# An eight-core vision tower in fp32: other tails and openings of the FFN stages, and a reworked scan stage

## The chip, the cores and the metric

The program runs on 8 cores of one Trainium2 chip. Cores 2i and 2i + 1 work on the same image of a batch of four. The metric is the device time in microseconds of the slowest core. Three runs of the kernel before took 663.68, 646.69 and 646.86 us; the median is 646.86. Names of engines are those of the profile: PE is TensorE, DVE VectorE, ACT ScalarE, POOL GpSimd, SP SyncE.

## The reference, cut to what matters

```python
h = layernorm(patchify(x) @ W) * gamma            # 256 patches and a class token, 256 wide
# layer 0: gated linear attention, 16 heads; FFN: one shared unit and 8 routed experts (1024 hidden), top 2
h = h + attn0(layernorm(h));  h = h + sum_e cw[:, e] * (silu(x @ w1[e]) @ w2[e])
# layer 1: attention; FFN of 16 gated experts (256 hidden), 4 of them, out of 2 of 4 groups
h = h + attn1(norm(h));  h = h + sum_e we[:, e] * ((silu(x @ W1[e].T) * (x @ W3[e].T)) @ W2[e].T)
# layer 2: attention; FFN of 32 gated experts (128 hidden) and 8 that return x, top 6
h = h + attn2(norm(h));  h = h + moe2(norm(h))
# layer 3: state space (512 inner, 16 states, A = -exp(A_log)), run over the sequence
x, z = split(norm(h) @ W_in);  u = silu(x);  delta = softplus(u @ W_delta + b_delta)
state_t = exp(delta_t * A) * state_{t-1} + delta_t * B_t * u_t
y_t = sum_n C_t[n] * state_t[:, n] + D_param * u_t
h = h + (y * silu(z)) @ W_out
# FFN of 8 experts (1024 hidden), top 1;  the output is the tower's tokens in fp32
```

## The kernel before, in words

Every core holds all T = 258 columns of its image (feature on the partitions, two blocks of 128) and goes through the stages a0, f0, a1, f1, a2, f2, a3, f3 one after the other; only a3's outputs and f3 are cut to the 130 columns that the core owns (OWN). Both cores of a pair thus do the same work until a3. Which half a core owns is data (the constant `first`): a3 exchanges the first and the second half of the columns with predicated copies, so that the own columns always lie in the same place (`own`).

The order of the work is written out by hand. Each stage has one function for each engine (`a0_pe`, `a0_dve`, ...), which issues instructions in program order with `wait_ge` on semaphores; nothing is scheduled by a tool. SyncE loads weights in a fixed list of loads into a ring of eight 1 MB slots.

**Precision.** Weights and activations of a0, f0, f1 and f2 are split into a high part (ScalarE copies, `high_up`, `high_dn`, L786, L799) and a low part (VectorE subtracts, `low_up`, `low_dn`, L792, L805); a product is then three matmuls (`split3`, L272). f3 and a3 are not split.

**a0** goes through eight pairs of heads. Per pair n TensorE issues `mix(n)` (L436 to L441, waits for `pair_added`), scores of n + 1, `output(n)` (L449) and the projection of n + 2; VectorE masks the scores, adds the output into HT (`add(n)`, L603) and prepares pair n + 2. In pairs 4 to 7 each splits one of four pieces of f0's first up weights.

**f0** is a plain FFN: unit u has four groups of hidden columns and an output; TensorE does the hidden part of unit u + 1 ahead of the outputs of unit u. VectorE takes the high part of the hidden values (L1215), then splits a piece of the next up weights (L792), one of the down weights (L805) and the low part of the hidden values (L1226), with steps of the routing between. The routing weights are turned to rows by TensorE (`turn`, L717) and multiply the outputs (L1195).

**f1 and f2** are gated FFNs of 16 and 32 small units. In step s TensorE does the hidden groups of unit s and the output of unit s - lag. Weights are split ahead of use: up by `ahead` units, down so that the piece of unit s - lag + lead is made in step s, into five buffers in f1 and eleven in f2. The product of gate and up (L1046, L1048) is multiplied with rows of routing weights (L1030), copied to a high part (ScalarE, L1014) and a low part (VectorE, L1034). Steps after the last unit, in which only outputs are left, are the tail.

**a3** projects u and z, then delta; the scans run in STEPS = 32 steps, 8 (PAIRS) in each of four blocks of 128 channels, a step being two states of the 16 in a block. For a step TensorE spreads delta·B·u over the partitions (`inputs`, L1823), ScalarE makes exp(delta·A) (L1903, buffers dA3), VectorE scans (L1970, buffers hb3), GpSimd multiplies with C (L2029, L2033) and adds the two states in even steps (L2031), and TensorE adds the steps into y's bank (`total`, L1833). C's columns are made by `rows_of_c` (L1791) and spread by `spread_c` (L1800). `finish` (L1977, L1979) adds D·u and multiplies with silu(z); `output` (L1838) projects back.

**keep_clock** (L189) issues matmuls whose result nobody reads, as many as its argument says (two records each).

## Time and profile before

| | us |
|---|---|
| three runs | 663.68, 646.69, 646.86 |
| median | 646.86 |
| profiled execution | 647.76 |
| span of its slowest core, core 1 | 646.2 |
| spans of cores 0, 2 to 7 | 635.5, 643.5, 642.6, 641.4, 640.4, 642.1, 639.5 |
| core 1, busy: PE, DVE, ACT, POOL | 598.6, 413.3, 311.1, 91.0 |
| core 1, from norm to norm: a0, f0, a1, f1 | 77.1, 118.8, 58.2, 89.9 |
| core 1, from norm to norm: a2, f2, a3 | 49.9, 90.2, 77.1 |

A row of the timeline has the start, the duration, the engine, the line, the operation and its tiles; several like instructions in a row are one row (x8), whose duration is from the first's start to the last's end. Durations of TensorE's matmuls overlap, so the pace is the distance of two starts. What stands in brackets is how long the engine had been idle and which instruction released it. The granted clock is a share of full speed: 1 is 2.4 GHz, 0.5 is 1.2 GHz.

### The profile page before, as it was taken

The page shows a single profiled execution, that of the slowest core. Times are in us where ns is not written, and L with a number is a line of the kernel's source. Part 1 is how long each engine was busy: PE and PEld are TensorE (multiplying, and loading weights), DVE is VectorE, ACT ScalarE, POOL GpSimd, SP SyncE. Part 2 cuts the span into 40 slices and gives each one's busy share as a digit, 9 for nine tenths or more (in the row PEclk, how much of TensorE's full clock was granted, in tenths as well). Part 3 has the DMA queues.
Part 4 walks back from the last instruction along what each step waited for, and adds up shares of the span by engine and source line. Part 5 has one row for each costly group of instructions (what it writes and reads, how often), then busy time and mean ns, then how long its engine had stood idle before and what let it go on. Part 6 is the DMA issues. An engine that isn't in the chain of part 4 may idle for free.

```text
span 646.2 us, 15673 instructions; the slowest of 8 cores (635.5 to 646.2 us)
## 1 busy us (share of the span) xinstructions
PE 598.6 (93%) x5277; PEld 553.3 (86%) x5277; DVE 413.3 (64%) x1007; ACT 311.1 (48%) x744; POOL 91.0 (14%) x122
## 2 busy tenths in 40 slices
PE   8799998989999999899997999999989899979997
PEld 7799788989999888799996764799988888869997
DVE  1677666986885577678876364489976268961101
ACT  2823226633644345457654235377653566624331
POOL 0122210013352000000000100000100065640100
PEclk9999899999999999999897999999996989999999
DMA  8713342198323046536531231028941100110950
GB/s 239 252 67 132 133 140 122 13 309 302 149 75 112 2 131 197 182 145 252 208 149 65 77 120 66 1 69 271 392 168 67 57 10 2 65 40 28 329 227 9
DMA packets 14283, 86.83 MB, mean 134 GB/s; under 512 B 1596, under 2 KB 2302, under 8 KB 6014
## 3 DMA queue, kind: packets, MB, share of 16 engines
q1 hardware_dynamic: 14206, 85.83, 38.0%
q8 instruction: 45, 0.74, 0.5%
...
HBM read 85.62 MB, written 0.20 MB: 133 GB/s over the span
## 4 chain that ended last, share of the span: by engine, by line
PE 74%; DVE 9%; issue 8%; ACT 7%; DVEq 0%; ACTq 0%; POOL 0%; POOLq 0%
PE ps L272 34%; PE ps L749 4%; PE ps L1138 4%; PE ps L189 3%; PE ps L410 3%; PE ps L1823 2%; DVE hb L1970 2%; PE ps L449 1%; PE ps L1490 1%; PE ps L1312 1%; PE ps L1288 1%; PE ps L1278 1%; PE ps L388 1%; PE ps L1545 1%; PE ps L279 1%
## 5 line engine op out<-in xcount | busy, mean ns | idle before, releaser
L189 PE MATMUL ps<-mean_sb 128*128 128x128 f32 x346 | 47.4, 285 | 4.1 <-DVE HT L1415 1.6
L189 PEld LDWEIGHTS ps<-mean_sb 128*128 128x128 f32 x346 | 43.7, 199 | 7.1 <-issue 7.0
L1970 DVE TENSOR_TENSOR_SCAN hb<-dA,h,ps 128x256 f32<-128x256 f32 x64 | 42.4, 723 | 7.4 <-PE ps L1833 5.0
L1161 ACT ACTIVATE f0raw<-ps 128x516 f32<-128x516 f32 x36 | 21.9, 609 | 42.5 <-PE ps L272 40.5
L1241 POOL TENSOR_TENSOR HT<-HT,f0scaled 128x516 f32<-128x516 f32 x8 | 27.0, 3373 | 95.7 <-DVE f0scaled L1195 95.5
L1166 ACT ACTIVATE f3hid<-ps,vecs 128x130 f32<-128x130 f32 x64 | 20.2, 366 | 33.2 <-PE ps L749 33.2
L1823 PE MATMUL ps<-dg,dt 128*128 128x256 f32 x128 | 34.1, 389 | 0.9 <-DVE hb L1970 0.9
L1193 DVE SCALAR_TENSOR_TENSOR f3scaled<-ps,vecs,f3rows 128x130 f32<-128x130 f32 x16 | 4.9, 347 | 43.9 <-PE ps L1138 36.1
L1903 ACT ACTIVATE dA<-d,a3c 128x256 f32<-128x256 f32 x64 | 28.3, 500 | 8.1 <-DVE hb L1970 7.5
L749 PE MATMUL ps<-XN,ring 128*128 128x130 f32 x256 | 30.0, 275 | 0.7 <-DVE XN L240 0.7
L225 ACT ACTIVATE SQ<-XC 128x258 f32<-128x258 f32 (+1 forms) x17 | 7.1, 420 | 47.7 <-DVE XC L248 47.6
L1138 PE MATMUL ps<-f3hid,ring 128*128 128x130 f32 x256 | 30.0, 274 | 0.0
L749 PEld LDWEIGHTS ps<-XN,ring 128*128 128x128 f32 x256 | 29.2, 190 | 0.8 <-issue 0.8
L1138 PEld LDWEIGHTS ps<-f3hid,ring 128*128 128x128 f32 x256 | 29.3, 190 | 0.0
L1823 PEld LDWEIGHTS ps<-dg,dt 128*128 128x128 f32 x128 | 22.4, 194 | 4.0 <-issue 1.6
L272 PE MATMUL ps<-f0hid0hi,f0wd0hi 128*128 128x258 f32 x80 | 23.5, 294 | 2.1 <-DVE f0scaled L1195 2.1
L272 PE MATMUL ps<-f0hid0hi,f0wd0lo 128*128 128x258 f32 x80 | 23.3, 291 | 0.0
L272 PE MATMUL ps<-f0hid0lo,f0wd0hi 128*128 128x258 f32 x80 | 23.3, 291 | 0.0
L272 PE MATMUL ps<-xshi,f0wu0hi 128*128 128x258 f32 x76 | 21.7, 286 | 1.1 <-ACT f0raw L1161 1.1
L1344 ACT ACTIVATE at<-ps,nmax 128x257 f32<-128x257 f32 (+1 forms) x32 | 13.1, 422 | 19.8 <-DVE nmax L1394 19.8
L1699 POOL MEMSET vt<- 128x512 f32 x1 | 0.5, 524 | 153.7 <-DVE HT L1059 153.7
L1046 DVE SCALAR_TENSOR_TENSOR f1prod<-ps,vecs,f1sig 128x258 f32<-128x258 f32 x32 | 15.4, 481 | 9.4 <-ACT f1sig L1006 9.3
(749 smaller groups left out, 2097.9 us busy)
## 6 DMA issues: line engine op xcount, KB each, us to landing
...
```

The source lines that it names most:

```text
L189: pe.matmul(ps[:, bank, 0:P], x, x, start=True, stop=True)
L272: mm = pe.matmul(out, w[i], x[j], start=(first and n == 0), stop=(last and n == 2))
L410: yield pe.matmul(ps[r0:r1, 4 + h, c0:c0 + x.shape[1]], lhs[rows], x, start=True, stop=True)
L749: mm = pe.matmul(self.bank(u * f.groups + g, i), raw("f3_up", u)[:, col:col + P], XN[:, k, 0:w], start=(k == 0), stop=(k == C - 1))
L1046: ins = dve.scalar_tensor_tensor(q, x, vec("f1_b3")[:, s * f.mt + g:s * f.mt + g + 1], self.sig[G % 2], ALU.add, ALU.mult)
L1138: mm = pe.matmul(out, raw("f3_dn", u)[:, col:col + P], self.hid[u % 2][0][:, m, :], start=first, stop=last)
L1161: act.activation(self.raw[G % 3], self.bank_pair(G), ACT.Silu).then_inc(self.sem("sig"), 1)
L1166: ins = act.activation(self.hid[u % 2][0][:, m, :], self.bank(G, i), ACT.Relu, bias=vec("f3_b1")[:, u * f.mt + m:u * f.mt + m + 1])
L1241: pool.tensor_tensor(self.h[:, :, 0:w], self.h[:, :, 0:w], self.scaled[u % 2], ALU.add).then_inc(self.sem("added"), 1)
L1823: mm = pe.matmul(state_in(q)[:, :, t * P:(t + 1) * P], dt3[ct % 2][:, t, :], dg3[:, t, 2 * j:2 * j + 2, :], start=True, stop=True)
L1903: e = act.activation(dA3[q % DA][:, i, :], d3[:, ct, 1:N], ACT.Exp, scale=a3c[:, col:col + 1])
L1970: ins = dve.tensor_tensor_scan(hb3[q % HB][:, i, :], dA3[q % DA][:, i, :], state_in(q)[:, i, :], h03[:, ct, n:n + 1], ALU.mult, ALU.add)
```

## The change

**a0 and f0.** A table `A0_SPARE` says which pieces of f0's weights are split in which pair of a0: instead of four pieces of unit 0's up weights in pairs 4 to 7 there are twelve in pairs 3 to 7: all of unit 0's up and down weights and unit 1's up weights, five of them in pair 6. f0's steps of unit 0 split nothing. The routing goes eight steps instead of two ahead of f0's loop, and the turn stands behind the first hidden group of unit 1 instead of between the two outputs of unit 0.

**f1 and f2.** Two (f1) and three (f2) routing steps move from ahead of the loop into it. f1's lead becomes 4 and it has seven buffers for split down weights. ScalarE copies the down weights before the high part of the hidden values. From the second tail step on TensorE issues keep_clock(2) before each output.

**a3.** The norm is written out: centring, then the swap on the centred values while the variance is computed, with a swap of the two halves' reciprocal deviations. D·u is now one matmul with a diagonal matrix of D_param as the first term of each y bank; finish is one product. There are eight scan buffers (hb3) and six dA3 instead of four each; `total` runs three steps behind the scan (SUM_LAG). inputs(0) and inputs(1) stand ahead of `rows_of_c`, and C's rows are copied after the second scan. Softplus, the first values, du and finish stand one or two steps later. The last step's product with C is VectorE's, and `total` adds its two states. keep_clock is issued in `columns_of_b` (2), after `turn_du(0)` (3), and before and after the last total (3 each).

```diff
-FFNS = [..., Ffn("f1", 16, 2, True, 16, 16, 4, T, 3, 7, 2, 2, 4, 10),
+FFNS = [..., Ffn("f1", 16, 2, True, 16, 16, 4, T, 3, 7, 4, 2, 4, 10),
...
+        A0_SPARE = [[], [], [], [("up", 0, 0)], [("up", 0, 1), ("up", 0, 2)], [("up", 0, 3), ("dn", 0, 0)],
+                    [("dn", 0, 1), ("dn", 0, 2), ("dn", 0, 3), ("up", 1, 0), ("up", 1, 1)], [("up", 1, 2), ("up", 1, 3)]]
...
-                if n >= 4:
-                    f0.low_up(dve, 0, n - 4)
+                for kind, u, g in A0_SPARE[n]:
+                    (f0.low_up if kind == "up" else f0.low_dn)(dve, u, g)
                 add(n)
...
+                if p == "f1":
+                    self.wd += [[ar.take(f"{p}wd{s}{x}", f.dn_w, dtype=fr) for x in ("hi", "lo")] for s in (5, 6)]
...
                         if g == 0 and 0 <= o < f.units:
+                            if s > f.units:
+                                self.wait(pe, "raw", f.units * f.groups)
+                                keep_clock(pe, 2, bank=0)
                             self.output(pe, o)
...
-                for _ in range({"f1": 7, "f2": 9}[self.p]):
+                for _ in range({"f1": 5, "f2": 6}[self.p]):
                     next(route)
...
+                        if G == f.groups and f.split:
+                            self.turn(pe)
...
-                        if f.split and u + 1 < f.units:
+                        if f.split and 0 < u and u + 1 < f.units:
                             self.low_up(dve, u + 1, g)
...
-        dA3 = [ar.take(f"dA3{i}", 2, SCAN) for i in range(4)]
-        hb3 = [ar.take(f"hb3{i}", 2, SCAN) for i in range(4)]
+        dA3 = [ar.take(f"dA3{i}", 2, SCAN) for i in range(6)]
+        hb3 = [ar.take(f"hb3{i}", 2, SCAN) for i in range(8)]
+        dD3, rs3 = ar.take("dD3", KT, P), ar.take("rs3", OWN)
...
+                if j == 0:
+                    if ct >= 2:
+                        pe.wait_ge(sem("a3_y"), ct - 1)
+                    pe.wait_ge(sem("a3_dD"), KT)
+                    pe.matmul(y_out(ct), dD3[:, ct, :], u3[:, ct, own], start=True, stop=False)
...
             turn_du(0)
+            keep_clock(pe, 3, bank=3)
+            inputs(0)
+            inputs(1)
             rows_of_c()
...
-                if q:
-                    total(q - 1)
+                if q >= SUM_LAG:
+                    total(q - SUM_LAG)
...
-            dve.tensor_copy(XN[:, :, 0:OWN], XP[:, :, 0:OWN]).then_inc(sem("a3_xp"), 1)
+            n3.centre(dve)
+            dve.wait_ge(sem("ln_sq"), n3.n + 1)
+            dve.tensor_copy(XN[:, :, 0:OWN], XC[:, :, 0:OWN]).then_inc(sem("a3_xp"), 1)
...
+            dve.copy_predicated(SQ[:, 1, own], first[:, 0, :], rs3).then_inc(sem("a3_xp"), 1)
...
-                dve.scalar_tensor_tensor(y, u3[:, ct, own], vec("D_param")[:, ct:ct + 1], y_out(ct), ALU.mult, ALU.add).then_inc(sem("a3_yd"), 1)
-                dve.wait_ge(sem("a3_yd"), ct + 1)
-                dve.tensor_tensor(y, y, r3[:, ct, :], ALU.mult).then_inc(sem("a3_y"), 1)
+                dve.tensor_tensor(y3[ct], y_out(ct), r3[:, ct, :], ALU.mult).then_inc(sem("a3_y"), 1)
...
+            dve.tensor_tensor(h[:, :, kept], h[:, :, kept], c3[:, 2 * PAIRS - 2:2 * PAIRS, :], ALU.mult).then_inc(sem("a3_hl"), 1)
```

Line numbers of the changed kernel are a few higher than those of before (L792 became L798, L805 became L811, L1970 became L2009).

**VectorE at pair 6 of a0**, from the gating of pair 6 (`og`) over the mask (`at`) and the pieces of f0's weights to the addition into HT. Before:

```order
L593 TENSOR_TENSOR lastv<-vl_77,ps 128x1 [waits a0_last]
L596 TENSOR_TENSOR og_73<-ps,g_58 128x256 [waits pair_o,a0_vg]
L598 SCALAR_TENSOR_TENSOR og_73<-ps,lastv,g_58 128x1 [waits a0_lastv]
L588 COPY_PREDICATED at_69<-consts,ps 128x386 [waits pair_s]
L588 COPY_PREDICATED at_70<-consts,ps 128x386
L792 TENSOR_TENSOR f0wu0lo<-ring,f0wu0hi 128x2x256 [waits ff_wuhi]
L603 TENSOR_TENSOR HT<-HT,ps 128x257 [waits pair_y]
L603 TENSOR_TENSOR HT<-HT,ps 128x257
L593 TENSOR_TENSOR lastv<-vl_77,ps 128x1 [waits a0_last]
L596 TENSOR_TENSOR og_73<-ps,g_59 128x256 [waits pair_o,a0_vg]
```

And now:

```order
L599 TENSOR_TENSOR lastv<-vl_77,ps 128x1 [waits a0_last]
L602 TENSOR_TENSOR og_73<-ps,g_58 128x256 [waits pair_o,a0_vg]
L604 SCALAR_TENSOR_TENSOR og_73<-ps,lastv,g_58 128x1 [waits a0_lastv]
L594 COPY_PREDICATED at_69<-consts,ps 128x386 [waits pair_s]
L594 COPY_PREDICATED at_70<-consts,ps 128x386
L811 TENSOR_TENSOR f0wd0lo<-ring,f0wd0hi 128x512 [waits ff_wdhi] x3
L798 TENSOR_TENSOR f0wu1lo<-ring,f0wu1hi 128x2x256 [waits ff_wuhi] x2
L609 TENSOR_TENSOR HT<-HT,ps 128x257 [waits pair_y]
L609 TENSOR_TENSOR HT<-HT,ps 128x257
L599 TENSOR_TENSOR lastv<-vl_77,ps 128x1 [waits a0_last]
L602 TENSOR_TENSOR og_73<-ps,g_59 128x256 [waits pair_o,a0_vg]
```

Ahead of the addition of pair 6 stand five pieces (three of down weights, two of up weights) where one stood, and two instead of one ahead of the addition of pair 7.

**VectorE in the tail of f1**, where `f1wd` is the split of a down weight, `f1prod` the product with the routing rows and `f1hid` the low part of the hidden values. Before:

```order
L805 TENSOR_TENSOR f1wd3lo<-ring,f1wd3hi 128x512 [waits ff_wdhi]
L1030 TENSOR_TENSOR f1prod_140<-f1prod_140,f1rowsb 128x516 [waits ff_rows3,ff_raw]
L1034 TENSOR_TENSOR f1hid2lo<-f1prod_139,f1hid2hi 128x516 [waits ff_hi]
L805 TENSOR_TENSOR f1wd4lo<-ring,f1wd4hi 128x512 [waits ff_wdhi]
L1030 TENSOR_TENSOR f1prod_141<-f1prod_141,f1rowsb 128x516 [waits ff_rows3,ff_raw]
L1034 TENSOR_TENSOR f1hid0lo<-f1prod_140,f1hid0hi 128x516 [waits ff_hi]
L805 TENSOR_TENSOR f1wd0lo<-ring,f1wd0hi 128x512 [waits ff_wdhi]
L1030 TENSOR_TENSOR f1prod_142<-f1prod_142,f1rowsb 128x516 [waits ff_rows3,ff_raw]
L1034 TENSOR_TENSOR f1hid1lo<-f1prod_141,f1hid1hi 128x516 [waits ff_hi]
```

And now:

```order
L811 TENSOR_TENSOR f1wd1lo<-ring,f1wd1hi 128x512 [waits ff_wdhi]
L1041 TENSOR_TENSOR f1prod_144<-f1prod_144,f1rowsb 128x516 [waits ff_rows3,ff_raw]
L1045 TENSOR_TENSOR f1hid2lo<-f1prod_143,f1hid2hi 128x516 [waits ff_hi]
L1041 TENSOR_TENSOR f1prod_145<-f1prod_145,f1rowsb 128x516 [waits ff_rows3,ff_raw]
L1045 TENSOR_TENSOR f1hid0lo<-f1prod_144,f1hid0hi 128x516 [waits ff_hi]
L1041 TENSOR_TENSOR f1prod_146<-f1prod_146,f1rowsb 128x516 [waits ff_rows3,ff_raw]
L1045 TENSOR_TENSOR f1hid1lo<-f1prod_145,f1hid1hi 128x516 [waits ff_hi]
L1041 TENSOR_TENSOR f1prod_147<-f1prod_147,f1rowsb 128x516 [waits ff_rows3,ff_raw]
L1045 TENSOR_TENSOR f1hid2lo<-f1prod_146,f1hid2hi 128x516 [waits ff_hi]
L1045 TENSOR_TENSOR f1hid0lo<-f1prod_147,f1hid0hi 128x516 [waits ff_hi]
```

The last splits of down weights now stand earlier: the last five units have none among their products and differences, where before the units up to the third last had one.

**TensorE at the start of a3's scans**: C's rows (`ps<-u`, 16x130), inputs of a step (`dg`, `dt`), C spread (`ct`), and the delta of the second block (`ps<-u`, 128x257). Before:

```order
L1791 MATMUL ps<-u_231,ring 16x130 x4
L1823 MATMUL ps<-dg_245,dt_246 128x2x128 [waits a3_dt,a3_dg_low,a3_r]
L1823 MATMUL ps<-dg_245,dt_246 128x2x128
L1800 MATMUL ps<-ct_248,consts 128x130 [waits a3_ct]
L1800 MATMUL ps<-ct_248,consts 128x130
L1823 MATMUL ps<-dg_245,dt_246 128x2x128 [waits a3_dg_low]
L1823 MATMUL ps<-dg_245,dt_246 128x2x128
L1800 MATMUL ps<-ct_248,consts 128x130 [waits a3_ct]
L1800 MATMUL ps<-ct_248,consts 128x130
L1778 MATMUL ps<-u_231,ring 128x257 [waits a3_dt]
L1778 MATMUL ps<-u_231,ring 128x257 x3
L1823 MATMUL ps<-dg_245,dt_246 128x2x128 [waits a3_dg_high]
```

And now:

```order
L1839 MATMUL ps<-dg_249,dt_250 128x2x128 [waits a3_dt,a3_dg_low,a3_r]
L1839 MATMUL ps<-dg_249,dt_250 128x2x128
L1839 MATMUL ps<-dg_249,dt_250 128x2x128 [waits a3_dg_low]
L1839 MATMUL ps<-dg_249,dt_250 128x2x128
L1807 MATMUL ps<-u_235,ring 16x130 x4
L1816 MATMUL ps<-ct_252,consts 128x130 [waits a3_ct]
L1816 MATMUL ps<-ct_252,consts 128x130
L1816 MATMUL ps<-ct_252,consts 128x130 [waits a3_ct]
L1816 MATMUL ps<-ct_252,consts 128x130
L1793 MATMUL ps<-u_235,ring 128x257 [waits a3_dt]
L1793 MATMUL ps<-u_235,ring 128x257 x3
L1839 MATMUL ps<-dg_249,dt_250 128x2x128 [waits a3_dg_high]
```

The inputs of the first two steps stand ahead of C's rows and of both spreads; those of the third step stand behind C's rows, two spreads and the delta of the second block.

## Rows read from the trace of the kernel before

**Rows 1.** Spans and granted clock by core.

```profile
core 0: 635.5 us, clock 0.990
core 1: 646.2 us, clock 0.974
```

**Rows 2.** Core 1 by stretch: length, busy PE, PEld, DVE, ACT, POOL, PEclk, DMA, GB/s.

```profile
339.50:361.00 21.50, 16.60 (x109) 15.71 (x108) 13.78 (x23) 8.76 (x15) 0.00 (x0) 0.84 0.28 99
479.00:501.00 22.00, 19.23 (x101) 17.36 (x100) 13.43 (x38) 9.51 (x24) 0.00 (x0) 0.69 0.34 130
```

**Rows 3.** Timeline, last pairs of a0: VectorE, then TensorE.

```profile
88.75 0.67 DVE L792 TENSOR_TENSOR f0wu0lo<-ring,f0wu0hi 128x512 fp32r<-128x512 f32 x1
89.34 0.74 DVE L603 TENSOR_TENSOR HT<-HT,ps 128x257 f32<-128x257 f32 x2
88.55 2.39 PE L189 MATMUL ps<-mean_sb 128*128 128x128 f32 x20
90.78 0.28 PE L436 MATMUL ps<-lastp,consts 128*128 128x1 f32 x2
```

**Rows 4.** Timeline, f0: TensorE.

```profile
115.28 0.28 PE L272 MATMUL ps<-f0hid0hi,f0wd0hi 128*128 128x258 f32 x1
118.14 0.49 PE L717 MATMUL ps<-consts,route_cw 128*9 128x128 f32 x3
```

**Rows 5.** Timeline, start of f1: VectorE, then TensorE.

```profile
288.13 0.20 DVE L906 SCALAR_TENSOR_TENSOR route_cw<-route_cw,route_red 128x48 f32<-128x48 f32 x1
289.03 0.49 PE L717 MATMUL ps<-consts,route_cw 128*16 128x128 f32 x3
307.65 1.10 PE L984 MATMUL ps<-cwt,vecs 16*128 16x258 f32 x4 [0.86 <-DVE f1hid0lo L1034]
```

**Rows 6.** Timeline, end of f1: TensorE, then VectorE.

```profile
342.43 0.36 PE L272 MATMUL ps<-f1hid2hi,f1wd3hi 128*128 128x258 f32 x1 [1.80 <-DVE f1hid2lo L1034]
345.11 0.55 PE L272 MATMUL ps<-f1hid0hi,f1wd4hi 128*128 128x258 f32 x1 [0.74 <-DVE f1hid0lo L1034]
360.67 1.06 PE L189 MATMUL ps<-mean_sb 128*128 128x128 f32 x8
345.75 0.69 DVE L805 TENSOR_TENSOR f1wd2lo<-ring,f1wd2hi 128x512 fp32r<-128x512 f32 x1 [0.78 <-ACT f1wd2hi L799]
```

**Rows 7.** Timeline, start and end of f2: TensorE.

```profile
423.74 0.36 PE L272 MATMUL ps<-xshi,f2wu3hi 128*128 128x258 f32 x1 [1.42 <-DVE f2prod L1048]
481.69 0.36 PE L272 MATMUL ps<-f2hid0hi,f2wd7hi 128*128 128x258 f32 x1 [1.05 <-DVE f2hid0lo L1034]
500.72 1.05 PE L189 MATMUL ps<-mean_sb 128*128 128x128 f32 x8
```

**Rows 8.** Timeline, swap in a3: VectorE, then TensorE.

```profile
506.47 0.30 DVE L1934 COPY XN<-XN 128x260 f32<-128x260 f32 x1
507.59 1.32 PE L1765 MATMUL ps<-XN,ring 128*128 128x257 f32 x5 [1.41 <-DVE XN L1937]
```

**Rows 9.** Timeline, scans of a3: TensorE, VectorE, GpSimd.

```profile
518.14 1.92 PE L1791 MATMUL ps<-u,ring 128*16 128x130 f32 x8
521.84 2.66 DVE L1970 TENSOR_TENSOR_SCAN hb<-dA,h,ps 128x256 f32<-128x256 f32 x4 [0.61 <-PE ps L1823]
531.53 2.92 DVE L1970 TENSOR_TENSOR_SCAN hb<-dA,h,ps 128x256 f32<-128x256 f32 x4 [2.40 <-PE ps L1833]
568.46 0.32 DVE L1977 SCALAR_TENSOR_TENSOR y<-u,vecs,ps 128x130 f32<-128x130 f32 x1
568.88 0.64 DVE L1979 TENSOR_TENSOR y<-y,r 128x130 f32<-128x130 f32 x1
577.31 0.30 DVE L1979 TENSOR_TENSOR y<-y,r 128x130 f32<-128x130 f32 x1
574.78 0.69 POOL L2029 TENSOR_TENSOR hb<-hb,c 128x260 f32<-128x260 f32 x1 [0.59 <-DVE hb L1970]
575.62 0.46 POOL L2031 TENSOR_TENSOR hb<-hb 128x130 f32<-128x130 f32 x1
```

95 lines of the change are left out of this document (57 added, 38 removed).

## The prediction, made before the changed kernel was run

> **What bounds the kernel now.** I read the spans of the cores first. All eight do the same work up to the last half-width stage, yet core 0 needs 635.5 us and core 1 646.2, and the granted clocks go with it, 0.990 against 0.974 [rows 1]. So 10.7 us of the time shown is clock that core 1 lost, and the metric is the slowest core. Second, the table of busy shares on the page: TensorE is by far the fullest engine in every stage, so what it waits for, or does slowly, is the time. Third, the stretches: over the end of f1 (339.5 to 361) the mean clock is 0.84, over the end of f2 (479 to 501) 0.69 [rows 2]. A mean of 0.84 over 21.5 us is 21.5 x 0.16 / 0.5 = 6.9 us at the lower level (1.2 GHz), 0.69 over 22 us is 13.6 us of it. Last the timeline, gap by gap: each term below starts from such a gap, the idle time in brackets at the end of a row and who ended it. TensorE's gaps are short (0.7 to 1.8 us in the rows below, and VectorE's longest wait in the scans 2.40 [rows 5 to 9]), so the change can only win many small pieces.
>
> The profiled execution took 647.76 us, 0.90 above the median of 646.86, and its slowest core spans 646.2, so 1.54 us lie around the span. The sum is made on core 1 of that execution; I carry it over to the median by taking the 0.90 off.
>
> **a0 end.** Four pieces more are split on VectorE in pair 6, ahead of the addition into HT. One piece moves the next start by 89.34 - 88.75 = 0.59 us [rows 3]. TensorE's mix of pair 7 waits for that addition; before, it ends at 89.34 + 0.74 = 90.08 and mix starts at 90.78 behind twenty dummy matmuls that last 2.39 from 88.55 [rows 3]; those are cover only and wait for nothing, so they don't move mix. With 4 x 0.59 = 2.36 the addition ends at 92.44 and mix starts near 92.6: **+1.8**. ScalarE copies the same pieces ahead of VectorE, one for one, and does not set the pace. Pairs 3, 4, 5 and 7 carry one piece more each; there TensorE's scores and projections of the next pair cover it. If that cover is gone each costs 0.59, at most +2.4 more; the other end is 0, if TensorE's own work of pair 6 were still going on at 92.4, which the dummies at 88.55 exclude.
>
> **f0.** The splits for unit 0's down weights and unit 1's up weights now lie ready, so VectorE loses two operations of 0.59 in each of four groups and TensorE no longer waits for them while it fills unit 1. I put the outputs of unit 0, which start at 115.28 [rows 4], 1.0 earlier. The turn of the routing weights, 0.49 at 118.14 in the midst of these outputs [rows 4], moves in front of them, behind unit 1's first group, where VectorE's hidden pieces were awaited anyway. So **-1.5** (1.0 and 0.49); ends 0 (routing, of which eight steps now stand ahead of the loop, is late and holds the turn up) and -2.9 (all the splits, 4 x 0.59, and half the turn). Later units are as before: the scale of each unit on VectorE is untouched.
>
> **Starts of f1 and f2.** Two or three of the routing's steps are moved behind the first product. This empties gaps of 0.7 in f1 and 1.42 at 423.74 in f2 [rows 7], but the steps are only later: f1's combine weights are ready at 288.13 + 0.20 and TensorE turns them at 289.03 [rows 5]. Some 0.9 us of routing now stands behind that product, so the weights come at about 289.0 and the turn at 289.1; by the same count in f2 it comes when TensorE reaches the turn. **0** for both; bounds -1.4 (all of the gaps) and +0.9. The new order on ScalarE puts the copy of a weight piece ahead of hid, which VectorE needs later: the gap of 0.86 at 307.65 [rows 5] shrinks to some 0.3, **-0.5**.
>
> **End of f1.** Before, each of the last outputs needs a piece split, a product and a difference on VectorE, which itself waits 0.78 for ScalarE's copy of the piece, since only five buffers hold such pieces: the starts are 345.11 - 342.43 = 2.68 apart, and so are the next three [rows 6]. With seven buffers and a lead of 4, three of the splits come ahead of the tail; VectorE then needs 3 x 0.6 = 1.8 per output, later 1.2. TensorE needs 12 matmuls, 12 x 0.119 = 1.43 (the spacing within f0's outputs, (118.14 - 115.28) / 24 = 0.119 [rows 4]), and the new keep_clock(2), four dummies of 0.12 = 0.48 (2.39 / 20 [rows 3]): 1.91 in all, TensorE-bound. Eight outputs from 342.43 end at 342.43 + 7 x 1.91 + 1.43 = 357.23; before, at 360.67 [rows 6]: **-3.4**. Ends: 0, if the pace of 2.7 is not the buffers' doing, and -6.8, if the dummies fell into waits anyway (7 x 0.48 more). This term does not hang on the clock before, as the old chain was VectorE's and ScalarE's; it does after.
>
> **End of f2.** Units are half as large: 0.72 + 0.48 = 1.20 per output, VectorE 1.2. From 481.69 [rows 7] fourteen such outputs end at 481.69 + 13 x 1.20 + 0.4 for the first, which comes later, + 0.72 = 498.4. Core 1 ended at 500.72 [rows 7], but with 13.6 us at half clock; I estimate 2.3 for that (eight outputs, each 6 matmuls slower by 0.10, less what waits hid), so without it its old tail ends at 498.4 too. So **0** by itself and **-2.3** if the clock stays up. Does it? In the rows the clock falls behind waits of 1.05 to 1.8 us on TensorE with short bursts between; the dummies fill just these waits, so I count the 2.3. The Trainium skill, in TensorE: Matmul & The Clock Gate, Part 1, says that the throttled state is the default and that activity releases it; by that rule the two tails should run at full clock, and core 1 gains the 2.3. The trace agrees so far: the means of 0.974 to 0.990 over whole cores [rows 1] leave nearly all of the dense work at full clock.
>
> **a3, before the scans.** The swap of the two images' columns (copy at 506.47, TensorE at 507.59 after 1.41 idle: 1.12 [rows 8]) goes beside the variance; behind the rstd a predicated copy of half the size and the second product remain: **-0.5**. The four scaled identities (0.3 each by the copy in [rows 8]) run while VectorE has nothing to do until TensorE has projected; uncovered they are +1.2. rows_of_c, 1.92 for eight matmuls at 518.14 [rows 9], leaves the path to scan 0; VectorE's diagonals(1) and six dummies of 0.12 take most of its place: **-0.25**, between 0 and -1.9.
>
> **a3, the scans.** Two scans take 2.66 / 2 = 1.33 each. Scans 0 and 1 come early, but the third needs inputs(2), which now stand behind rows_of_c, two spreads of c and delta(1): I put it 2.3 later against scan 0 than before (the 1.92, less what inputs had waited, and c's copy). Eight buffers take away the wait for totals, as the 2.40 at 531.53 [rows 9], and by scan 4 only 0.4 of the lateness is left. Then the finish of a block: from 568.46 to 568.88 + 0.64 it takes 1.06, 0.98 to the next scan, now one product with one operand in PSUM, which I put at 0.33 by the 0.30 at 577.31 [rows 9]: 3 x 0.65 = -1.95. With small waits around the deltas scan 31 ends **-1.4** against scan 0. The second finish operation takes 0.64 while GpSimd works and 0.30 when it is idle [rows 9]. The Trainium skill, SBUF — State Buffer, "SBUF: two separate sides", says that VectorE with two SBUF inputs and GpSimd exclude each other at a shared port pair; the new form has one input in PSUM, so by that rule 0.33 holds. If it were 0.64 all the same, the term is -1.0 and the stage -0.5.
>
> **a3, the end.** Last scan, GpSimd's product and its addition (0.46 at 575.62), total, two finish operations, output: now one VectorE product (about 0.4, as two additions of that width take 0.74 [rows 3]), total, one finish operation. GpSimd's two take 0.69 + 0.46, less 0.4 is 0.75, and a first finish operation of 0.32 with its hand-over goes, 0.4: **-1.15** [rows 9]; ends 0 (the dummies before the last total run long) and -1.5. a3 in all: -0.5 - 0.25 - 1.4 - 1.15 = **-3.3**.
>
> **Sum.** +1.8 - 1.5 - 0.5 - 3.4 - 3.3 = -6.9 on a core whose clock is as before, with -2.3 for f2 on core 1: -9.2. 646.86 - 9.2 = 637.7; I say **637.5**.
>
> **Rivals.**
> (1) The clock stays down in both tails as now. The tails are now bound by TensorE, dummies included, so half clock costs where it was hidden: half of 6.9 is +3.4, half of 13.6 is +6.8: 637.5 + 10.2 = 647.7, just slower than before. It decides from about 19 us of half clock in the two stretches together. For: the old rows 0.84 and 0.69. Against: the dummies. If both tails ran wholly at it, +14.8 and +16.7: 669.
> (2) Covered gains: the a0 pieces cost more than they return (the openings of f1 and f2 slip by the +0.9, the pairs by up to 2.4), the third scan's lateness stays: +1.8 + 2.3: about 641.5. For: VectorE is the fuller engine there.
> (3) More than I see: with gaps gone, core 1 also loses its other short half-clock stretches (3.4 us in other stages; 1.5 each by the differences between cores), and the scans go at 1.3 throughout: 3 to 6 more, about 632.5. Core 0's 635.5 against 646.2 [rows 1] shows how much clock is worth.
>
> **Chances.** Forecast 0.42, rival 1 0.14 and its extreme 0.03, rival 2 0.21, rival 3 0.20. A difference of 2% is 12.9 us, what a measurement of this kernel can tell from no change: faster is below 633.9, slower above 659.8. Faster 0.20 (rival 3), slower 0.03, same 0.77. The range reaches over rivals 2 and 3 and leaves out rival 1: 630.5 to 645.5.
>
> **What will show it.** a0: mix of pair 7 starts 1.5 to 2 later against its norm. f0: outputs of unit 0 start 1 to 1.5 earlier against the stage's start. f1: last starts 1.9 apart with clock 1.00 behind 340; 2.7 again means that buffers weren't it. f2: 1.2 apart. a3: third scan late, no wait over 1 us for totals, one operation of 0.33 per block. Wrong above all if the clock in the two tails stays below 0.95.

## The result, and the profile after

The undisturbed executions of the changed kernel took 637.75 and 638.47 us, against 646.69 to 647.25 before: the ratio is 0.9867, with a 95% interval of 0.9844 to 0.9889: faster by 1.3%, clear of the noise but under the 2% that the prediction calls faster. (Its median of four, 647.0, is no measure: in two of them, 655.5 and 655.7, one pair of cores ran at a clock of 0.95.) The profiled execution is that of 638.47; its slowest core, core 7, spans 636.9 us where core 1 spanned 646.2 [rows 1]. The spans and granted clocks of its fastest and its slowest core:

```profile
core 1: 631.2 us, clock 0.997
core 7: 636.9 us, clock 0.989
```

The cores now lie within 5.7 us of each other, at 0.989 to 0.997. The stages, measured from the first centring of one norm to that of the next (L248 in both kernels), on the slowest core and as the least of the eight cores. The least is that of a core without lost clock, except in f1 and f2 before: f1's 88.4 had 6.8 us at half clock, but a core without any took 88.5; in f2 every core had 3.4 to 13.7 us of it.

| us | a0 | f0 | a1 | f1 | a2 | f2 | a3 |
|---|---|---|---|---|---|---|---|
| before, core 1 | 77.1 | 118.8 | 58.2 | 89.9 | 49.9 | 90.2 | 77.1 |
| after, core 7 | 80.8 | 116.5 | 58.1 | 84.5 | 49.7 | 87.7 | 74.2 |
| before, least | 73.1 | 117.3 | 58.1 | 88.4 | 49.9 | 87.8 | 75.6 |
| after, least | 75.4 | 115.8 | 58.1 | 84.5 | 49.7 | 87.3 | 73.2 |

The sum of the least is -6.1 (forecast for a core whose clock is as before: -6.9). On the slowest core it is -9.7 within the stages (forecast: -9.2). Core 7 by stretch (length, busy PE, PEld, DVE, ACT, POOL, then clock, DMA share and GB/s): the end of a0, of f1 and of f2:

```profile
94.00:102.00 8.00, 6.99 (x35) 5.94 (x32) 3.43 (x15) 0.84 (x2) 0.00 (x0) 0.57 0.33 122
342.00:358.00 16.00, 15.74 (x133) 15.61 (x133) 10.62 (x18) 5.05 (x9) 0.04 (x1) 1.00 0.20 69
475.00:495.00 20.00, 19.06 (x161) 18.72 (x160) 13.17 (x37) 9.52 (x24) 0.00 (x0) 1.00 0.41 155
```

In the two tails the clock is 1.00, on all eight cores, where it was 0.84 and 0.69 on core 1 [rows 2]. At the end of a0 it is 0.57 on core 7, where no core had lost any before. The timeline there, VectorE, then TensorE (start, duration, engine, line, operation, tiles, idle before and releaser):

```profile
89.27 1.88 DVE L811 TENSOR_TENSOR f0wd0lo<-ring,f0wd0hi 128x512 fp32r<-128x512 f32 x3
91.06 1.29 DVE L798 TENSOR_TENSOR f0wu1lo<-ring,f0wu1hi 128x512 fp32r<-128x512 f32 x2
92.26 0.75 DVE L609 TENSOR_TENSOR HT<-HT,ps 128x257 f32<-128x257 f32 x2
93.16 0.35 PE L442 MATMUL ps<-lastp,consts 128*128 128x1 f32 x2 [1.70 <-DVE HT L609]
```

Three and two pieces stand ahead of the addition, which [rows 3] had 0.59 behind one piece; the dummies have run out, TensorE is idle for 1.70, and on this core the lower clock follows. On the seven other cores it does not fall there. From the mix of pair 6 to that of pair 7 it is 8.1 here, on core 1 before 6.2.

f1: first TensorE at the first gated product in the kernel before, then, after the change, the turn of the routing weights, the first output, then the pace of the tail (the first dummies of an output, its first matmul, that of the next, and the end):

```profile
283.24 0.36 PE L272 MATMUL ps<-xshi,f1wu1hi 128*128 128x258 f32 x1 [0.71 <-DVE f1prod L1046]
```

```profile
290.79 0.49 PE L723 MATMUL ps<-consts,route_cw 128*16 128x128 f32 x3 [0.70 <-DVE route_cw L912]
308.96 1.10 PE L995 MATMUL ps<-cwt,vecs 16*128 16x258 f32 x4 [0.46 <-DVE f1hid0lo L1045]
345.61 0.61 PE L189 MATMUL ps<-mean_sb 128*128 128x128 f32 x4
345.97 0.37 PE L275 MATMUL ps<-f1hid1hi,f1wd3hi 128*128 128x258 f32 x1
347.83 0.37 PE L275 MATMUL ps<-f1hid2hi,f1wd4hi 128*128 128x258 f32 x1
356.87 1.06 PE L189 MATMUL ps<-mean_sb 128*128 128x128 f32 x8
```

The gap of 0.71 that stood at f1's first product now stands at the turn (0.70), as the count of routing steps said. In the tail the starts are 1.86 (1.86 to 1.92 over all outputs and cores) apart, against 2.68 [rows 6]. In f2 it is the same:

```profile
422.78 0.49 PE L723 MATMUL ps<-consts,route_cw 128*33 128x128 f32 x3 [1.04 <-DVE route_cw L921]
482.96 0.37 PE L275 MATMUL ps<-f2hid1hi,f2wd0hi 128*128 128x258 f32 x1
484.12 0.37 PE L275 MATMUL ps<-f2hid2hi,f2wd1hi 128*128 128x258 f32 x1
```

1.16 apart, and a gap of 1.04 at the turn in place of the 1.42 [rows 7]. a3, from the swap to the scans and their end, VectorE:

```profile
499.77 0.31 DVE L1972 COPY_PREDICATED SQ<-consts,rs 128x130 f32<-128x130 uint32 x1
500.18 0.43 DVE L1974 TENSOR_TENSOR XN<-XC,SQ 128x260 f32<-128x260 f32 x1
511.25 0.23 DVE L2023 TENSOR_SCALAR bt<-ps,consts 128x16 f32<-128x16 f32 x1 [0.48 <-PE ps L1802]
514.75 2.66 DVE L2009 TENSOR_TENSOR_SCAN hb<-dA,h,ps 128x256 f32<-128x256 f32 x4 [1.12 <-PE ps L1839]
521.57 2.06 DVE L2009 TENSOR_TENSOR_SCAN hb<-dA,h,ps 128x256 f32<-128x256 f32 x3 [3.99 <-PE ps L1839]
541.01 0.27 DVE L2015 TENSOR_TENSOR y<-ps,r 128x130 f32<-128x130 f32 x1
566.33 0.43 DVE L2046 TENSOR_TENSOR hb<-hb,c 128x260 f32<-128x260 f32 x1 [0.17 <-DVE hb L2009]
567.91 0.29 DVE L2015 TENSOR_TENSOR y<-ps,r 128x130 f32<-128x130 f32 x1 [1.16 <-PE ps L1853]
```

The third scan waits 3.99 for TensorE (521.57), 6.8 behind the first. A finish in the midst of the scans is one operation of 0.27 now, where it was two, 0.32 and 0.64. From the first scan to the last it is 50.0, before 51.5; from the last to the next norm 5.6, before 6.5; but from a3's norm to the first scan 17.6 at best, as before, and 18.6 on five of the eight cores (before 19.2, on two), where the clock falls while the first inputs run.

### The profile page after: what moved, and what is told of

The parts are those of the page before. It is cut to its first block, busy times and chain, and to the rows that moved or that the text cites. A ratio compares the mean times of both kernels' runs of the same rounds, so it can differ in the third digit from the quotient of the medians.

```text
span 636.9 us, 15917 instructions; the slowest of 8 cores (631.2 to 636.9 us)
## 1 busy us (share of the span) xinstructions
PE 598.5 (94%) x5389; PEld 556.4 (87%) x5389; DVE 411.0 (65%) x1009; ACT 309.3 (49%) x745; POOL 90.1 (14%) x120
## 4 chain that ended last, share of the span: by engine, by line
PE 78%; DVE 8%; issue 7%; ACT 5%; DVEq 0%; POOL 0%; ACTq 0%; POOLq 0%
PE ps L275 33%; PE ps L189 5%; PE ps L755 5%; PE ps L1151 5%; PE ps L1839 4%; PE ps L416 3%; PE ps L1853 2%; PE ps L455 1%; PE ps L1504 1%; PE ps L1326 1%; PE ps L1302 1%; PE ps L1793 1%; PE ps L1292 1%; PE ps L1559 1%; PE ps L282 1%
## 5 line engine op out<-in xcount | busy, mean ns | idle before, releaser
L189 PE MATMUL ps<-mean_sb 128*128 128x128 f32 x448 | 64.4, 288 | 4.0 <-DVE HT L1429 1.6
L189 PEld LDWEIGHTS ps<-mean_sb 128*128 128x128 f32 x448 | 58.3, 201 | 7.3 <-issue 7.1
L2009 DVE TENSOR_TENSOR_SCAN hb<-dA,h,ps 128x256 f32<-128x256 f32 x64 | 42.6, 726 | 8.4 <-PE ps L1839 7.4
L1179 ACT ACTIVATE f3hid<-ps,vecs 128x130 f32<-128x130 f32 x64 | 20.1, 365 | 33.3 <-PE ps L755 33.3
L1931 ACT ACTIVATE dA<-d,a3c 128x256 f32<-128x256 f32 x64 | 26.9, 497 | 0.8 <-DVE d L1987 0.6
L1017 ACT ACTIVATE f1sig<-ps,vecs 128x258 f32<-128x258 f32 x32 | 15.3, 477 | 13.7 <-PE ps L275 13.7
```

The costliest lines, as they stand in the source:

```text
L189: pe.matmul(ps[:, bank, 0:P], x, x, start=True, stop=True)
L1017: act.activation(self.sig[G % 2], self.bank(G, 0), ACT.Silu, bias=bias).then_inc(self.sem("sig"), 1)
L1179: ins = act.activation(self.hid[u % 2][0][:, m, :], self.bank(G, i), ACT.Relu, bias=vec("f3_b1")[:, u * f.mt + m:u * f.mt + m + 1])
L1931: e = act.activation(dA3[q % DA][:, i, :], d3[:, ct, 1:N], ACT.Exp, scale=a3c[:, col:col + 1])
L2009: ins = dve.tensor_tensor_scan(hb3[q % HB][:, i, :], dA3[q % DA][:, i, :], state_in(q)[:, i, :], h03[:, ct, n:n + 1], ALU.mult, ALU.add)
```

## The experiments

All are read by stage, each stage by the least of the cores or by the range over the cores, so one kernel could carry edits in two stages. The ratio is to the kernel before on the same chip.

**The a0 pieces undone.**

```diff
-        A0_SPARE = [[], [], [], [("up", 0, 0)], ...]
+        A0_SPARE = [[], [], [], [], [("up", 0, 0)], [("up", 0, 1)], [("up", 0, 2)], [("up", 0, 3)]]
...
-                        if f.split and 0 < u and u + 1 < f.units:
+                        if f.split and u + 1 < f.units:
...
-                        if f.split and u:
+                        if f.split:
```

> The changed kernel with the spare pieces of a0 and the splits of f0's unit 0 as before; the turn and the eight routing steps of f0 as in the change. My theory: the extra pieces in pair 6 cost the 1.7 us gap in front of the mix of pair 7 and with it the clock on cores where it falls there, and give back 1.5 in f0. So a0 on a core with full clock is 2.3 shorter (75.4 becomes 73.1), no core has a half-clock stretch at 95 to 101, f0 is 1.0 to 1.5 longer (115.8 becomes 116.8 to 117.3), and the whole is 0.5 to 1 us shorter on a core with like clock, 1 to 3 on the slowest. Rival: the shift in f0 comes from the turn and the routing, not from the pieces; then f0 stays at 115.8 and the whole is 2.3 shorter.

Measured: 636.9 us, ratio 0.986 (0.982 to 0.990); a0 74.1 to 75.0 on the three cores that lost no clock in it, against 75.4 on the one such core of the changed kernel; no half clock at 95 on any core; f0 116.4 at least, 0.6 longer than 115.8. So the pieces give 0.6 in f0 and cost 0.4 to 1.3 in a0, without the clock; by subtraction the other 0.9 of f0's gain is the turn's and the routing's. The theory has the sign; a0 did not come down to its 73.1, and its split of f0's 1.5 was wrong.

**The dummies in the tails left out.**

```diff
                             if s > f.units:
                                 self.wait(pe, "raw", f.units * f.groups)
-                                keep_clock(pe, 2, bank=0)
```

> The changed kernel without keep_clock(2) before the outputs in the tails of f1 and f2. My theory: the dummies hold the clock, and without them it falls to the lower level in both tails as before; the f1 tail then has 12 matmuls at 0.215 = 2.6 per output while the clock is down, the f2 tail 1.3 to 1.7: f1 1 to 3 us longer than 84.5, f2 1 to 2.5 longer than 87.5 on the cores where it falls. Rival: with seven buffers VectorE's 1.8 per output leaves TensorE waits of only 0.4, so the clock stays up anyhow; then both stages have the same length or 0.2 to 0.5 less, and the dummies did nothing.

Measured: 632.2 us, ratio 0.9794 (0.9753 to 0.9834), f1 82.6 to 82.7 and f2 83.8 to 84.4. Both stages are shorter, as in the rival, and by more than it said: by the least, 1.9 and 3.5. Core 5's tail of f1 and its tail of f2 by stretch, then two starts in f1's tail and one in f2's:

```profile
339.00:353.00 14.00, 12.15 (x94) 11.64 (x95) 11.17 (x19) 6.27 (x12) 0.00 (x0) 1.00 0.30 114
466.00:488.00 22.00, 19.99 (x149) 19.25 (x147) 16.99 (x48) 11.51 (x31) 0.00 (x0) 0.92 0.43 144
```

```profile
344.07 0.36 PE L275 MATMUL ps<-f1hid1hi,f1wd3hi 128*128 128x258 f32 x1
345.88 0.36 PE L275 MATMUL ps<-f1hid2hi,f1wd4hi 128*128 128x258 f32 x1
475.62 0.55 PE L275 MATMUL ps<-f2hid1hi,f2wd8hi 128*128 128x258 f32 x1 [1.06 <-DVE f2hid1lo L1044]
```

In f1's tail the clock is 1.00 without dummies, on all cores. In f2's tail it is not: on six of the eight cores it is at half for 3.4 us behind TensorE's waits of 0.85 and 1.06 for VectorE, which are 0.32 and 0.61 long with the dummies. So the dummies did hold the clock there, but it was worth nothing: the six cores took 83.8 to 84.4 and the two at full clock 84.1 and 84.2, all some 3.5 less than with dummies. The outputs of f1 are 1.81 apart while VectorE still splits and 1.46 later; those of f2 on a core at full clock 1.01 and then 0.72, instead of 1.16.

**Five buffers and a lead of 2.**

```diff
-FFNS = [..., Ffn("f1", 16, 2, True, 16, 16, 4, T, 3, 7, 4, 2, 4, 10),
+FFNS = [..., Ffn("f1", 16, 2, True, 16, 16, 4, T, 3, 7, 2, 2, 4, 10),
-                if p == "f1":
-                    self.wd += [...]
```

> The changed kernel with f1's lead of 2 and five buffers of split down weights, as before; dummies, routing and the order on ScalarE as in the change. My theory: the last outputs of f1 are again 2.7 apart and f1 takes 87 to 88 instead of 84.5. Rival: the new order on ScalarE (the copy of the down weights ahead of the high part of the hidden values) takes away the wait of 0.78 by itself; then they are 1.9 to 2.0 apart and f1 stays near 84.5.

Measured: f1 84.5 to 84.7, the same as with seven buffers. The rival holds: the pace was not the buffers' doing. VectorE in this tail:

```profile
343.46 0.69 DVE L811 TENSOR_TENSOR f1wd2lo<-ring,f1wd2hi 128x512 fp32r<-128x512 f32 x1
344.06 0.69 DVE L1039 TENSOR_TENSOR f1prod<-f1prod,f1rowsb 128x516 f32<-128x516 f32 x1
344.67 0.69 DVE L1043 TENSOR_TENSOR f1hid1lo<-f1prod,f1hid1hi 128x516 fp32r<-128x516 f32 x1
345.27 0.69 DVE L811 TENSOR_TENSOR f1wd3lo<-ring,f1wd3hi 128x512 fp32r<-128x512 f32 x1
```

It splits, multiplies and subtracts without a wait, where it had waited 0.78 for each split [rows 6].

**ScalarE's order undone** (on the kernel without the tails' dummies), and **ScalarE's order alone, put into the kernel before** (the lines are those of the second; the first is the reverse):

```diff
+                        if 0 <= v < f.units:
+                            self.high_dn(act, v, 0)
                         if 0 <= r < f.units:
                             self.wait(act, "raws", r + 1)
                             self.wait(act, "out", r - 2)
                             act.copy(self.hid[r % 3][0], self.prod[r % len(self.prod)]).then_inc(self.sem("hi"), 1)
-                        if 0 <= v < f.units:
-                            self.high_dn(act, v, 0)
```

> The changed kernel without the dummies in the tails, and ScalarE's order of before in f1 and f2 (the high part of the hidden values ahead of the copy of the down weights). My theory, formed on the run with five buffers: the order alone takes VectorE's wait of 0.78 out of each tail output, and with it the gaps behind which the clock falls. Then the last outputs of f1 are 2.7 apart again, the clock falls in both tails, and f1 takes 87 to 90 and f2 87 to 90, against 82.7 and 84.2. Rival: seven buffers and the lead of 4 are as good a cure by themselves, since the copies come earlier; then f1 stays under 84, and only f2 is longer.

> The kernel before with one edit: ScalarE copies the down weights ahead of the high part of the hidden values in f1 and f2. My theory: this alone carries nearly all that the change gains in f1 and f2 and more: f1 83 to 83.5 instead of 88.4 to 90, f2 84 to 84.5 instead of 88 to 90, no half clock in either tail, and 10 to 12 us off the whole on the slowest core, so about 635. Rival: the buffers, the lead and the moved routing steps carry half of it: f1 86, f2 86, 640.

Measured with the order undone: 644.45 us; f1 85.8 to 87.3, f2 87.7 to 90.0. The timeline of its f1 tail, ScalarE, then VectorE, and the end of its f2 by stretch (core 4):

```profile
347.48 0.62 ACT L1024 CAST f1hid1hi<-f1prod 128x516 fp32r<-128x516 f32 x1 [1.55 <-DVE f1prod L1040]
348.00 0.61 ACT L805 CAST f1wd0hi<-ring 128x512 fp32r<-128x512 f32 x1
348.72 0.69 DVE L811 TENSOR_TENSOR f1wd0lo<-ring,f1wd0hi 128x512 fp32r<-128x512 f32 x1 [0.78 <-ACT f1wd0hi L805]
```

```profile
479.00:501.00 22.00, 19.23 (x102) 17.37 (x101) 13.66 (x36) 9.40 (x24) 0.00 (x0) 0.69 0.34 130
```

The 0.78 is back, and with it the clock of 0.69 on this core; over the cores the clock falls in f1's tail on seven and in f2's on five. ScalarE waits 1.55 for the product, copies it, and only then copies the weights that VectorE is waiting for, behind which stands the next product: the two engines wait for each other in a ring. The wait costs time without the clock too: f2 took 88.0 to 88.1 on the three cores at full clock, against 84.1, and f1 85.9 on the one. Seven buffers, lead and moved steps keep 2.6 of f1 even so (85.8 against 88.4), as only three outputs are 2.7 apart and the rest 1.5, and nothing of f2: the forecast of the theory was right for f2 and mostly too high for f1.

Measured with the order alone in the kernel before: 635.1 us, ratio 0.9836 (0.9793 to 0.9879); f1 83.2 to 83.7, f2 83.7 to 84.3. Core 1 in f2's tail:

```profile
470.00:492.00 22.00, 19.66 (x148) 17.93 (x146) 16.70 (x47) 11.53 (x30) 0.00 (x0) 1.00 0.39 144
```

One moved pair of lines does as much as the whole change (0.9836 against 0.9867, with intervals that overlap); in f1 and f2, where it acts, it wins 1.3 and 3.6 more than the change did. That no half clock would be left is not borne out: it falls for 3.4 us on three cores in f1's tail and on three others in f2's. Without dummies, f1 takes 83.2 with five buffers and 82.6 with seven, so buffers, lead and moved steps are together worth 0.6 once the order is right. The old order with the dummies was not tried; whether they would have held the clock there stays open.

**Scan buffers.** In the first run four of each kind, totals three steps behind; in the second totals one step behind as before (without the tails' dummies, and with the routing steps of f1 and f2 as before; the outputs of the first blocks stand behind the loop, as its step 32 is gone).

```diff
-        dA3 = [ar.take(f"dA3{i}", 2, SCAN) for i in range(6)]
-        hb3 = [ar.take(f"hb3{i}", 2, SCAN) for i in range(8)]
+        dA3 = [ar.take(f"dA3{i}", 2, SCAN) for i in range(4)]
+        hb3 = [ar.take(f"hb3{i}", 2, SCAN) for i in range(4)]
...
-        BC_AHEAD, DG_LOW, SUM_LAG = 4, 2, 3
+        BC_AHEAD, DG_LOW, SUM_LAG = 4, 2, 1
...
+            for ct in range(KT - 1):
+                output(ct, 1)
...
-                for _ in range({"f1": 5, "f2": 6}[self.p]):
+                for _ in range({"f1": 7, "f2": 9}[self.p]):
```

> The changed kernel with four scan buffers and four dA buffers, totals three steps behind as in the change. My theory: a scan then waits for the total of four steps before, which TensorE issues one step ahead of it: each scan waits for TensorE, the 32 scans take 53 to 60 us instead of 50.0. Rival: the scans are bound by TensorE's order alone (inputs, spreads of c, delta), and the buffers change less than 1 us.

> The changed kernel without the dummies in the tails, and in a3 four scan and four dA buffers with totals one step behind the scan as before; in f1 and f2 also seven and nine routing steps ahead of the loop as before. Read by stage. Theory for a3: the eight buffers carry the 1.1 won up to the ninth scan; with four it comes 17.4 or more behind the first instead of 16.3, and the late third scan is not made up for: last scan 51 to 53 instead of 50.0. Rival: the first eight scans are bound by TensorE's order, so it stays at 50.0 to 50.5. Theory for f1 and f2: moving the routing steps is worth 0 to 0.3 each (82.7 and 84.1 stay within that). Rival: it is worth the gaps, 0.7 and 1.4.

Measured: 702.2 us for the first, a3 135.4 to 139.3, from the first scan to the last 111 to 115 instead of 50. From the fifth on each scan waits for a total (L1853), as in the first row below, and TensorE, which waits for scans in turn, ran at half clock for 58 to 72 us of the stage. The theory has the sign; its range of 53 to 60 left out that TensorE's program order closes a ring, in which a scan waits for a total that stands behind inputs that wait for the scan before. That is read from the order of the waits; it was not tried apart. The second: the ninth scan 20.1 behind the first (16.3 with eight buffers), the last one 52.1 (second row). So eight scan buffers, six for dA and the lag of three are together worth 2.1 here.

```profile
531.07 1.38 DVE L2009 TENSOR_TENSOR_SCAN hb<-dA,h,ps 128x256 f32<-128x256 f32 x2 [1.58 <-PE ps L1853]
```

```profile
527.98 1.38 DVE L2010 TENSOR_TENSOR_SCAN hb<-dA,h,ps 128x256 f32<-128x256 f32 x2 [2.61 <-PE ps L1852]
```

f1 83.6 to 84.4 and f2 84.7 to 86.5 are those of the run with the old finish (83.5 to 84.3, 84.7 to 85.8), made on the same chip in the same round with the steps as changed: moving the routing steps is worth nothing that shows.

**The old finish, the old turn** (without the tails' dummies): D times u by VectorE in a finish of two operations, no diagonal matrices; in f0 the turn between the outputs and two routing steps ahead.

```diff
-                dve.tensor_tensor(y3[ct], y_out(ct), r3[:, ct, :], ALU.mult).then_inc(sem("a3_y"), 1)
+                y = y3[ct]
+                dve.scalar_tensor_tensor(y, u3[:, ct, own], vec("D_param")[:, ct:ct + 1], y_out(ct), ALU.mult, ALU.add).then_inc(sem("a3_yd"), 1)
+                dve.wait_ge(sem("a3_yd"), ct + 1)
+                dve.tensor_tensor(y, y, r3[:, ct, :], ALU.mult).then_inc(sem("a3_y"), 1)
...
```

> The changed kernel without the dummies in the tails, and in a3 D times u added by VectorE in a finish of two operations as before, without the diagonal matrices; in f0 also the turn between the outputs of unit 0 and two routing steps ahead of the loop as before. Read by stage. Theory for a3: three finishes in the scans cost 0.65 each more and the last one 0.4: last scan 51.5 to 52 behind the first instead of 50.0, last scan to norm 6.0 instead of 5.6. Rival: VectorE has slack between the scans there, and the scans stay within 0.5 of 50.0. Theory for f0: turn and routing are worth 0.9, so f0 takes 116.8 instead of 115.9. Rival: the pieces carry it all, and f0 stays at 115.9.

Measured: last scan 51.5 to 51.6 behind the first, 5.9 to 6.0 from it to the norm. The finish is worth 1.5 in the scans and 0.3 behind them:

```profile
551.16 0.32 DVE L2009 SCALAR_TENSOR_TENSOR y<-u,vecs,ps 128x130 f32<-128x130 f32 x1
551.59 0.64 DVE L2011 TENSOR_TENSOR y<-y,r 128x130 f32<-128x130 f32 x1
```

These two rows against the one of 0.27 above. f0 says nothing here, as stretches of it ran at a clock of 0.81 (see the last section); that turn and routing give 0.9 thus rests on the subtraction above alone.

**The start of a3**: without both sets of dummies there, and with four inputs ahead of C's rows (both without the tails' dummies).

```diff
-                keep_clock(pe, 2, bank=3)
...
-            keep_clock(pe, 3, bank=3)
```

> The changed kernel without the dummies in the tails and without keep_clock(2) in columns_of_b and keep_clock(3) behind the first turn in a3. Theory: keep_clock(2) delays the last product of columns_of_b and so VectorE's first diagonal by 0.4, and the dummies do not keep the clock, which fell there on five cores of eight: from the norm to the first scan 17.2 on a core with full clock instead of 17.6, and 18.2 where it falls. Rival: without them the clock falls on all cores and for longer: 18.5 to 19.2 on all.

```diff
-            inputs(0)
-            inputs(1)
+            for q in range(BC_AHEAD):
+                inputs(q)
             rows_of_c()
...
-                if q >= 2:
-                    inputs(q)
...
-                if q == 1:
+                if q == 2:
                     dve.wait_ge(sem("a3_ctps"), 1)
```

> The changed kernel without the dummies in the tails, with inputs(0) to inputs(3) ahead of rows_of_c and C's rows copied after the third scan. Theory: the third scan then starts about 2.8 after the first instead of 6.8, but TensorE's work up to the ninth scan is the same and it is TensorE that bounds it; only its two gaps of 0.9 and 0.3 close: the ninth scan comes 0.5 to 1.2 earlier and the last one too; a3 is 72 to 72.7 instead of 73.2. Rival: the late third scan is made up for by nothing, and all of the 4 us are won.

Measured without the dummies: the first scan 17.3 to 18.5 behind the norm, but the last scan 50.8 to 51.3 behind the first, a3 73.9 to 74.9, against 73.2 on seven cores and 74.2 on one with them. The first half of the theory holds (some 0.4 at best), the second does not: the clock now fell on all eight cores, 3.4 or 6.8 us each. The rival has the clock right and its 18.5 to 19.2 too high.

With the inputs first: third scan 2.6, ninth 17.7, last 51.5 behind the first on the six cores that lost no clock there, a3 74.6 to 74.7 (76.3 on the other two). Both accounts fail. The trace of core 0 says what came in place of the early third scan, VectorE, ScalarE, TensorE:

```profile
513.51 1.38 DVE L2006 TENSOR_TENSOR_SCAN hb<-dA,h,ps 128x256 f32<-128x256 f32 x2 [2.27 <-ACT dA L1928]
512.16 0.38 ACT L1939 COPY c<-ps 128x260 f32<-128x260 f32 x1 [5.51 <-PE ps L1815]
517.21 0.68 PE L1815 MATMUL ps<-ct,consts 128*128 128x130 f32 x4 [2.06 <-ACT c L1939]
```

The fourth scan waits 2.27 for its exp on ScalarE, which stands behind ScalarE's first copy of C; that copy comes late because C's rows do. Then TensorE waits 2.06 for a later copy of C, where it waited 0.33 with two inputs ahead. It is a third place where ScalarE's order holds up the others. That is read from the trace; another order was not tried.

**Two versions.** The pieces of pair 6 spread over VectorE's waits, and the same with the dummies in columns_of_b left out (both without the tails' dummies):

```diff
+                if n == HP - 2:
+                    pieces(2)
                 if n + 1 < HP:
                     mask(n + 1)
-                for kind, u, g in A0_SPARE[n]:
-                    (f0.low_up if kind == "up" else f0.low_dn)(dve, u, g)
+                pieces(1 if n == HP - 2 else len(spare))
                 add(n)
+                pieces(len(spare))
```

> The changed kernel without the dummies in the tails; in pair 6 of a0 VectorE splits two of the five spare pieces ahead of the mask of pair 7 (where it waited 1.43 for TensorE's scores), one between mask and addition, two behind the addition. Theory: the pieces themselves are free where VectorE waits, only their place cost; a0 on a core with full clock is 73.1 to 74.2 instead of 75.2, no half clock at 88 to 101, f0 stays at 115.9, and the slowest core is 1 to 3 us faster than the 632.2 of the run without the tails' dummies. Rival: the pieces delay the mask or ScalarE's copies come too late, and a0 stays at 75.2 or more.

> The kernel with the spread pieces (no dummies in the tails) and in a3 without keep_clock(2) inside columns_of_b; keep_clock(3) behind the first turn stays. Theory: of the two sets of dummies at a3's start, whose absence together made the scans 1.0 to 1.3 longer and the first scan 0.4 earlier, the one in columns_of_b is the one that delays VectorE's first diagonal and the other is the one that holds the clock; so the first scan comes 17.2 after the norm on a core with full clock, the last one 50.0 behind it, and a3 is 72.8. Rival: they act together; then the clock falls while the first inputs run, scans take 51, and a3 is 74. For the whole: 1 to 3 us less than the kernel with the spread pieces or the one without the tails' dummies would need on a chip of the same clock, ratio to before 0.974 to 0.980.

Measured: ratio 0.9756 (0.9713 to 0.9800) for the first, on a chip on which the kernel before took 657.5 us; a0 73.5 to 73.9 on the three cores with full clock. VectorE at the mask of pair 7 in the kernel before (core 1), then VectorE and TensorE of core 2 of this one:

```profile
87.79 1.06 DVE L588 COPY_PREDICATED at<-consts,ps 128x386 f32<-128x386 uint32 x2 [1.43 <-PE ps L410]
```

```profile
86.38 1.28 DVE L820 TENSOR_TENSOR f0wd0lo<-ring,f0wd0hi 128x512 fp32r<-128x512 f32 x2
87.88 1.07 DVE L594 COPY_PREDICATED at<-consts,ps 128x386 f32<-128x386 uint32 x2 [0.22 <-PE ps L416]
88.84 0.67 DVE L820 TENSOR_TENSOR f0wd0lo<-ring,f0wd0hi 128x512 fp32r<-128x512 f32 x1
89.43 0.75 DVE L609 TENSOR_TENSOR HT<-HT,ps 128x257 f32<-128x257 f32 x2
90.87 0.28 PE L442 MATMUL ps<-lastp,consts 128*128 128x1 f32 x2
```

The two early pieces leave 0.22 of the 1.43 that VectorE waited, and mix of pair 7 starts without a gap behind the dummies. The second: 630.49 us, ratio 0.9761 (0.9738 to 0.9783). On three cores the first scan comes 17.2 behind the norm, the last one 50.0 behind it, and a3 is 72.8 to 72.9, as in the theory; on the other five the clock falls for 3.4 us ahead of the first scan, it comes at 18.0 to 18.4, and a3 is 73.8 to 74.1. With both sets of dummies a3 was 73.2 on seven cores of eight, so leaving out this one wins 0.4 where the clock stays and loses 0.6 to 0.9 where it does not: no gain is shown. The time is the lowest of the study, 16 us under the kernel before, but its ratio is not told apart from 0.9756 and 0.9794, those of the kernels with the spread pieces and without the tails' dummies alone.

## Why the prediction came out as it did

The time was forecast as 637.5 and is 638.1, the mean of the two undisturbed executions; the range held it. Step by step:

- **a0, +1.8**: the distance of the last two mixes grew by 1.9 (core 7 against core 1), so cost and place were right, and the gap (1.70) is there. Over the stage it is 1.3 to 2.3 between cores without lost clock, and on core 7, where the clock falls behind the new gap, some 2 more: +3.7 on the slowest core. That TensorE's idle time can cost clock here as well was left out, though I had argued with it in the tails.
- **f0, -1.5**: -1.5; the shares were not 1.0 and 0.49 but 0.6 for the pieces and 0.9 for turn and routing.
- **Starts of f1 and f2, 0 and -0.5**: the gaps moved to the turns, 0.70 and 1.04; that at the first output went from 0.86 to 0.46, so -0.4.
- **End of f1, -3.4**: 1.86 to 1.92 per output instead of 1.91, -3.5 within the stage's -3.9. The size was right and the cause was wrong. I gave it to buffers and lead; five buffers do as well. It was the order of two copies on ScalarE, for which I had booked 0.5 at the start of f1. That the size fits is in part luck: the pace is that of 12 matmuls and the dummies, and any cure of VectorE's wait would have shown it.
- **End of f2, 0 and -2.3**: 1.16 to 1.18 per output for the 1.20; -0.5 by the least, -2.5 on the slowest core. The 2.3 for 13.6 us of half clock was somewhat high: with the order undone, cores with 13.7 us of it took 1.4 to 2.0 longer than cores with none. I thought the dummies would earn the clock. They held it in f2 and cost 1.9 and 3.5 in the two tails, more than the lost clock: what won the time was that VectorE's waits for ScalarE were gone.
- **a3, -3.3**: -2.4. Scans -1.5 (said -1.4), end -0.9 (said -1.15), start 0 (said -0.75). At the start 0.3 was won at the swap (said 0.5) and lost again to the two dummies in columns_of_b, which hold up VectorE's first diagonal: 511.25 is 0.48 of waiting. The identities cost nothing.
- **Rival 1**, half clock in the tails: refuted, 1.00 in both. **Rival 2**, covered gains: the third scan was late (6.8 behind the first, before 4.3), but by the ninth it was made up for (16.3, before 17.4), and only a0's end cost more than forecast. **Rival 3**, the other stretches of half clock go: in part; that near 307, on five cores before, is gone, that near 142, also on five, is left on one, that near 510 went from two cores to five, that near 71 from five to seven.

That the sum is so near is luck as well. On the slowest core a0, f0, f1, f2 and a3 made +3.7, -2.3, -5.4, -2.5 and -2.9, where +1.8, -1.5, -3.9, -2.3 and -3.3 had been forecast: the clock won in f0 and f1 paid for the clock lost in a0 and for what a3 fell short.

The Trainium skill's rule, in TensorE: Matmul & The Clock Gate, Part 1, that activity releases the throttle, agrees with these rows: 1.00 in both tails with the dummies; without them 1.00 in f1's, and half for 3.4 us on six of eight cores in f2's, behind waits of 0.85 and 1.06. My step from it to a gain was the mistake.

The finish with one operand in PSUM took 0.27, but that is no test of what SBUF — State Buffer, "SBUF: two separate sides", of the Trainium skill says of two SBUF inputs. The rows of GpSimd beside the finishes at 568.88 before and at 541.01 after:

```profile
568.67 0.69 POOL L2029 TENSOR_TENSOR hb<-hb,c 128x260 f32<-128x260 f32 x1 [0.59 <-DVE hb L1970]
541.24 0.69 POOL L2070 TENSOR_TENSOR hb<-hb,c 128x260 f32<-128x260 f32 x1 [0.59 <-DVE hb L2009]
```

The old second operation, with two SBUF inputs, starts 0.21 after GpSimd's product and ends 0.15 after it (0.64; 0.30 beside an idle GpSimd), which agrees with the page. The new one is all but over when GpSimd starts. How long it would take beside a busy GpSimd, no run here shows.
